# A graph network's attention loop: other flags, another engine for the shared weight, another order of set-up

## The edit

The flag that a column has no neighbour among the upper rows is now made from the degree (`no_upper`, 512 where it is so) and serves both the shared logit and the extra count; the flag of a column without any neighbour (`empty`) is made for four tiles at once. The rounded weighted h (`g_hi`) moves from ScalarE to GpSimd, directly behind the scaled h, and three small steps on the gate weights come later there. On TensorE the second row of logits, the second half of h and the upper self product move into the tile loop, and the upper products lag four tiles. ScalarE and VectorE have parts of the first normalization in another order.

```diff
@@ -343,19 +343,25 @@
                 pool.wait_ge(const_ready, 5)
                 pool.tensor_tensor(ws1[:], head_in[:, WS:WS + D], ident[:], ALU.add).then_inc(ws1_ready, 1)
 
+                def weigh_high(t):
+
+                    pool.wait_ge(weight_ready, t + 1)
+                    pool.tensor_scalar(g_hi[:, t, :], h[:, t, :], weight[:, t:t + 1], 1.0, ALU.mult, ALU.mult)\
+                        .then_inc(g_hi_ready, 1)
+
                 for t in range(1, AHEAD):
                     mark_absent(t)
                 for t in range(NT):
                     scale_h(t)
+                    weigh_high(t)
                     if t + AHEAD < NT:
                         mark_absent(t + AHEAD)
-                    if t == 4:
+                    if t == 5:
                         add_gates()
-                    if t == 5:
+                    if t == 6:
                         subtract_gates()
-                    if t == 6:
                         round_w()
-                        round_u()
+                round_u()
                 split_w()
 
                 def first_deviation(u):
...
@@ -441,34 +447,21 @@
                 def round_low(t):
                     act.activation(adjT[:, t, 0:H], adj_in[:, t, 0:H], ACT.Identity).then_inc(scalar_low_ready, 1)
 
-                def weigh_high(t):
-
-                    act.wait_ge(weight_ready, t + 1)
-                    act.activation(g_hi[:, t, :], h[:, t, :], ACT.Identity, scale=weight[:, t:t + 1])\
-                       .then_inc(g_hi_ready, 1)
-
                 copy_row(0)
                 round_high(0)
                 copy_h(0)
                 round_high(1)
                 exponentials(0)
                 round_high(2)
+                exponentials(1)
                 copy_row(1)
-                exponentials(1)
-                weigh_high(0)
                 round_high(3)
                 exponentials(2)
-                weigh_high(1)
                 copy_h(1)
-                round_high(4)
-                exponentials(3)
-                weigh_high(2)
-                for t in range(4, NT):
+                for t in range(3, NT):
                     if t + 1 < NT:
                         round_high(t + 1)
                     exponentials(t)
-                    weigh_high(t - 1)
-                weigh_high(NT - 1)
                 for t in FIRST_SCALAR_ROUNDS:
                     round_low(t)
 
...
@@ -481,27 +474,30 @@
                         i = act.activation(x1[:, t, :], y0(t), ACT.Identity, bias=nmr[:, t:t + 1], scale=yrs[:, t:t + 1])
                     i.then_inc(x1_ready[u], 1)
 
-                def norm_input(u):
-                    act.wait_ge(nmr_ready[u], 1)
-                    act.wait_ge(hN_hi_ready[u], 2)
-                    norm(u, 0)
-                    act.wait_ge(first_hN_hi_ready[u], 2)
-                    norm(u, 1)
+                def norm_input(u, p):
+                    if p == 0:
+                        act.wait_ge(nmr_ready[u], 1)
+                        act.wait_ge(hN_hi_ready[u], 2)
+                    else:
+                        act.wait_ge(first_hN_hi_ready[u], 2)
+                    norm(u, p)
 
                 def copy_input(u):
                     act.wait_ge(x1T_in_psum[u], 1)
                     act.activation(x1T[u][:], bC[u][:], ACT.Identity).then_inc(h_ready[u], 2)
 
+                norm_input(0, 0)
                 act.wait_ge(yT_in_psum, 1)
                 act.wait_ge(all_empty_ready, 1)
                 for p in range(2):
                     act.activation(yT[:, part(p)], yT_psum[:, part(p)], ACT.Identity, bias=all_empty[:])\
                        .then_inc(yT_ready, 1)
-                norm_input(0)
+                norm_input(0, 1)
                 for t in SCALAR_ROUNDS:
                     round_low(t)
                 copy_input(0)
-                norm_input(1)
+                norm_input(1, 0)
+                norm_input(1, 1)
                 copy_input(1)
 
                 def round_m(u, n):
...
@@ -598,20 +594,20 @@
                     dve.scalar_tensor_tensor(out=own_logit[:, c], in0=c_raw[:, c], scalar=ALPHA, in1=c_raw[:, c],
                                              op0=ALU.mult, op1=ALU.min).then_inc(own_logit_ready, 1)
 
-                def own_absent(t):
+                def mark_no_upper(t):
 
 
                     c = slice(t, t + 1)
                     dve.wait_ge(deg_ready, t + 1)
-                    dve.tensor_scalar(c_absent[:, c], deg[:, c], 0.0, ABSENT, ALU.is_le, ALU.mult)\
-                       .then_inc(c_absent_ready, 1)
+                    dve.tensor_scalar(no_upper[:, c], deg[:, c], 0.0, float(H), ALU.is_le, ALU.mult)\
+                       .then_inc(no_upper_ready, 1)
 
                 def own_logits(t):
 
                     dve.wait_ge(own_logit_ready, t % HT // 2 + 1)
-                    dve.wait_ge(c_absent_ready, t + 1)
-                    dve.tensor_scalar(nlogit[:, t, H:H + 1], c_absent[:, t:t + 1], own_logit[:, t % HT:t % HT + 1], None,
-                                      ALU.add).then_inc(c_col_ready, 1)
+                    dve.wait_ge(no_upper_ready, t + 1)
+                    dve.tensor_scalar(nlogit[:, t, H:H + 1], no_upper[:, t:t + 1], ABSENT / H,
+                                      own_logit[:, t % HT:t % HT + 1], ALU.mult, ALU.add).then_inc(c_col_ready, 1)
 
                 def logits(t):
 
...
@@ -622,18 +618,19 @@
                                              1.0, nlogit[:, t, H:H + 1], ALU.add, ALU.min, nmax[:, t:t + 1])\
                        .then_inc(logit_ready, 1)
 
-                def mark_empty(t):
+                def mark_empty(half):
+
+
+                    dve.wait_ge(logit_ready, half * HT + HT)
+                    dve.tensor_scalar(empty[:, tiles(half)], nmax[:, tiles(half)], ABSENT / 2, 1.0, ALU.is_ge, ALU.mult)\
+                       .then_inc(empty_ready, 1)
+
+                def extras(t):
 
 
                     c = slice(t, t + 1)
-                    dve.wait_ge(logit_ready, t + 1)
-                    dve.tensor_scalar(empty[:, c], nmax[:, c], ABSENT / 2, float(H), ALU.is_ge, ALU.mult)\
-                       .then_inc(empty_ready, 1)
-
-                def extras(t):
-                    c = slice(t, t + 1)
-                    dve.wait_ge(empty_ready, t + 1)
-                    dve.tensor_scalar(extra[:, c], deg[:, c], -1.0, empty[:, c], ALU.add, ALU.add)\
+                    dve.wait_ge(no_upper_ready, t + 1)
+                    dve.tensor_scalar(extra[:, c], deg[:, c], no_upper[:, c], -1.0, ALU.add, ALU.add)\
                        .then_inc(extra_ready, 1)
 
                 def totals(t):
...
@@ -664,30 +661,32 @@
 
                 leaky_row(0)
                 leaky_own(0)
-                own_absent(0)
+                mark_no_upper(0)
+                extras(0)
                 own_logits(0)
                 for t in range(NT + 2):
-                    now, one, two = t < NT, 1 <= t <= NT, t >= 2
+                    now, one, two, more = t < NT, 1 <= t <= NT, t >= 2, t + 1 < NT
                     if now:
                         logits(t)
+                    if t == 2:
+                        leaky_row(1)
                     if t == 0:
                         leaky_own(1)
-                    if t == 2:
-                        leaky_row(1)
-                    if now:
-                        mark_empty(t)
+                    if t == HT - 1:
+                        mark_empty(0)
+                    if t == NT - 1:
+                        mark_empty(1)
                     if one:
                         totals(t - 1)
-                    if now:
-                        extras(t)
+                    if more:
+                        mark_no_upper(t + 1)
                     if one:
                         invert(t - 1)
-                    if t + 1 < NT:
-                        own_absent(t + 1)
+                    if more:
+                        extras(t + 1)
+                        own_logits(t + 1)
                     if one:
                         shared_weight(t - 1)
-                    if t + 1 < NT:
-                        own_logits(t + 1)
                     if two:
                         weigh_low(t - 2)
 
...
@@ -737,20 +736,23 @@
                     norm_high(u, 0)
                     if u == 0:
                         dve.wait_ge(all_empty_in_psum, 1)
-                        dve.tensor_scalar(all_empty[:], all_empty_psum, 1.0 / H, None, ALU.mult)\
+                        dve.tensor_scalar(all_empty[:], all_empty_psum, 1.0, None, ALU.mult)\
                            .then_inc(all_empty_ready, 1)
                     norm_high(u, 1)
-                    if u == 0:
-                        for t in VECTOR_ROUNDS:
-                            dve.tensor_copy(adjT[:, t, 0:H], adj_in[:, t, 0:H]).then_inc(vector_low_ready, 1)
-                    dve.wait_ge(hN_hi_ready[u], 2)
```

(52 more changed lines are left out.)

## What the kernel has to compute

```python
# one attention layer, then five gated steps, each with a residual and a layernorm
h = x @ others_weight                        # 1024 x 128 for each batch entry
e = u1[:, idx1] + u2[:, idx2]                # u1 = h @ a1, u2 = h @ a2
e = jnp.where(e >= 0, e, ALPHA * e)
att = jnp.where(adj > 0, e, NEG_BIG)
att = jax.nn.softmax(att, axis=1)            # over the rows, for each column k
out = jnp.einsum('bik,bkl->bil', att, h) + x @ self_weight
x = _layernorm(x + out)
# five steps of: m = adj @ h; gates z, r from m and h; h = (1 - z) * h + z * tanh(...)
x = _layernorm(x + h_after_five_steps)
```

## The kernel as it stood

| what | before |
|---|---|
| median of 3 runs | 127.81 us (127.77 to 128.93) |
| the profiled execution | 127.57 us, span 125.5 us |
| PE busy in the span | 113.8 us (91%) |
| DVE / ACT / POOL busy | 77.0 / 67.9 / 54.2 us |
| granted clock of the 8 cores | 0.985 to 0.993 |
| PE / DVE / ACT / POOL busy in 20 to 25 us | 4.52 / 4.93 / 4.94 / 2.97 us |
| PE / DVE / ACT / POOL busy in 15 to 20 us | 2.93 / 4.89 / 4.73 / 1.98 us |
| copy of a row of logits, ACT L423 | 0.58 us |
| leaky shift of a row of logits, DVE L589 | 0.70 us |
| copy of a half of h, ACT L433 | 0.59 us |
| empty flag of one tile, DVE L630 | 0.15 us |
| scaled h of tiles 0, 1, 2 starts, POOL L338 | 15.95, 18.16, 20.05 us |

### Its profile

The page is one execution under the profiler, slowest core; times in us unless marked ns, Lnnn a source line. Parts: engine busy times, 40 slices in busy tenths (PEclk is TensorE's granted clock), DMA queues, the critical chain, the costliest instruction groups (busy, mean ns, idle before and its releaser), DMA issues.

```text
span 125.5 us, 1777 instructions; the slowest of 8 cores (124.5 to 125.5 us)
## 1 busy us (share of the span) xinstructions
PE 113.8 (91%) x568; PEld 89.5 (71%) x568; DVE 77.0 (61%) x242; ACT 67.9 (54%) x145; POOL 54.2 (43%) x78
## 2 busy tenths in 40 slices
PE   6989849889998899999999999999999999999920
PEld 6968638868865576867777687776877668788910
DVE  0208499997787367762478714796137962289680
ACT  4012999978984376721577314774237651464241
POOL 3005154677828603492042930419504099540470
PEclk9999999999999999999999999999999999999995
DMA  4899997000000000000000000000000000000005
GB/s 47 142 316 292 339 315 283 8 0 0 3 0 8 0 0 0 0 3 0 0 0 0 5 0 0 0 0 0 0 0 0 5 0 0 0 0 0 0 0 167
DMA packets 2600, 6.07 MB, mean 48 GB/s; under 512 B 416, under 2 KB 1312, under 8 KB 2592
## 3 DMA queue, kind: packets, MB, share of 16 engines
q1 hardware_dynamic: 2448, 5.90, 16.3%
q10 hardware_dynamic: 144, 0.07, 0.2%
HBM read 5.44 MB, written 0.52 MB: 48 GB/s over the span
## 4 chain that ended last, share of the span: by engine, by line
PE 59%; DVE 9%; DMA 8%; issue 8%; POOL 6%; ACT 6%; SPq 2%; DVEq 0%; POOLq 0%; ACTq 0%
PE bank L977 25%; DMA adj_in<-adj_turned 8%; PE bank L986 5%; PE bank L990 5%; PE bank L987 5%; PE bank L1035 4%; PE bank L929 3%; DVE hT L780 3%; POOL absent L295 3%; DVE bank L776 3%; PE bank L1027 2%; PE bank L1022 2%; PE bank L1023 2%; POOL hs L338 2%; ACT x L481 2%
## 5 line engine op out<-in xcount | busy, mean ns | idle before, releaser
L977 PE MATMUL bank<-adjT,hN_hi 128*128 128x512 f32 x80 | 23.0, 401 | 0.3 <-DVE hN_hi L721 0.3
L977 PE MATMUL bank<-adjT,hN_lo 128*128 128x512 f32 x80 | 22.5, 403 | 0.4 <-DVE hN_lo L727 0.4
L387 POOL TENSOR_TENSOR adj_in<-adj_in,hT 128x512 f32<-128x512 f32 x6 | 7.8, 1296 | 29.0 <-ACT adj_in L522 29.0
L977 PEld LDWEIGHTS bank<-adjT,hN_lo 128*128 128x128 f32 x80 | 14.5, 188 | 3.8 <-DVE hN_lo L727 0.9
L977 PEld LDWEIGHTS bank<-adjT,hN_hi 128*128 128x128 f32 x80 | 14.6, 188 | 3.6 <-issue 0.7
L757 DVE TENSOR_TENSOR m_lo<-bank,m_hi 128x512 fp32r<-128x512 f32 x10 | 6.9, 688 | 12.3 <-ACT m_hi L509 12.3
L513 ACT ACTIVATE adj_in<-bank,bias 128x512 f32<-128x512 f32 x10 | 6.9, 689 | 10.9 <-PE bank L990 9.4
L509 ACT ACTIVATE m_hi<-bank 128x512 fp32r<-128x512 f32 x10 | 6.0, 599 | 12.1 <-PE bank L977 12.1
L986 PE MATMUL bank<-m_hi,gate_hi 128*128 128x512 f32 x29 | 12.4, 427 | 0.0
L929 PE MATMUL bank<-hs,prob 128*128 128x128 f32 x64 | 9.3, 288 | 3.0 <-POOL hs L338 2.8
L990 PE MATMUL bank<-m_lo,gate_hi 128*128 128x512 f32 x29 | 11.5, 398 | 0.0
(11 more groups left out here) (135 smaller groups left out, 243.3 us busy)
## 6 DMA issues: line engine op xcount, KB each, us to landing
adj_in<-adj_turned SPq DMA_DIRECT2D x8, 512.0 KB, 10.4
xT<-x_turned SPq DMA_DIRECT2D x1, 512.0 KB, 6.7
gate_in<-gate_w SPq DMA_DIRECT2D x1, 512.0 KB, 13.7
out<-adj_in SPq DMA_DIRECT2D x3, 128.0 KB, 2.2
head_in<-head SPq DMA_DIRECT2D x1, 128.0 KB, 7.6
head_in<-head SPq DMA_DIRECT2D x1, 65.0 KB, 2.5
out<-adj_in ACTq DMA_DIRECT2D x1, 64.0 KB, 2.0
out<-adj_in SPq DMA_DIRECT2D x1, 64.0 KB, 2.0
```

The lines of the kernel that those rows point to most:

```text
L387: pool.tensor_tensor(rest[u], rest[u], before(n)[u][:], ALU.mult).then_inc(rest_ready[u], 1)
L977: i = pe.matmul(bM[o][:], part[k][:, q, :], adjT[:, k * HT + q, cols(o)], start=(first and part is parts[0] and q == 0), stop=(last and pa ...
```

## On the chip

New time over old: 1.0563, so slower.

| what | before | after |
|---|---|---|
| median | 127.97 us (4 runs) | 135.63 us (4 runs, 134.66 to 136.44) |
| ratio of the fast runs | | 1.0563, 95% interval 1.0449 to 1.0676: slower |
| slowest core's span in the profiled execution | 125.5 us | 132.9 us |
| spans of the 8 cores | 124.5 to 125.5 us | 128.8 to 132.9 us |
| granted clock of the 8 cores | 0.985 to 0.993 | 0.941 to 0.972 |

The account below looks back on a forecast made before the run. The tile loop was taken as bound by VectorE's program order. Ring 3.9, faster periods -0.3 and GpSimd 0.5 make 4.1; tail 1.3 and normalization -0.5 give 4.9 us more: 132.6 us, from 130.6 to 134.2.

Parts of the forecast that it names:

- The ring of in-order queues: Set-up products moved into the tile loop on TensorE make ScalarE and VectorE wait; minimum of tile 4 plus 3.9 us.
- the longer tail of upper products: Behind the last eight products on TensorE: ten shared and six flag products, about 3.5 us, instead of six and four: plus 1.3.
- the earlier normalization: First normalization on ScalarE comes earlier and gives back about 0.5 us.
- the granted clock: Risk outside the sum: TensorE's longer idle stretches might cost it granted clock, making the time longer; no size given.
- the minimum of tile 4: VectorE's shifted minimum in the tile loop, forecast to start near 24.4 us, not 20.53: plus 3.9.
- The second scaled h: Held by the second row of logits, its copy and shift; forecast near 19.5 us, not 18.16.
- The faster loop: Tile loop on VectorE without the one-column flag, about 0.08 us less a tile; four faster periods give back 0.3 us.
- GpSimd's added work ahead of the last scaled h: The weight and two gate steps on GpSimd ahead of the last scaled h add 0.5 us.

## Review

### Why the direction was right and the size too small

The forecast was 132.6 us, from 130.6 to 134.2 (4.9 us on 127.8 would be 132.7), and the change took 135.63. It is slower for two reasons: waits that go round through the in-order queues, about 4 us, and TensorE's clock, which fell to its lower level in and around these waits, about 3.2 us.

**The ring of in-order queues is the main cause, as forecast.** It was said that the second row of logits behind the first tile's products, and the second half of h behind the second tile's, would hold ScalarE and VectorE. With the moved set-up products put back ahead of the loop the changed kernel took 127.25 us, 0.9972 of the kernel before, against a ratio of 1.0563 for the change. With two of them moved and nothing else changed the kernel before took 132.42 us, ratio 1.0415, and its one core without the lower clock in the loop needed 129.3 us, where the cores of the kernel before need 124.5 to 125.5. The new flags, the weight on GpSimd, the longer tail of upper products and the earlier normalization together cost nothing while there is no ring. Whether they and the third moved product cost something on top of it is open: the ratios 1.0415 and 1.0563 are 1.9 us apart, and their intervals just overlap.

**The step that failed: the granted clock was named as a risk and given no price in the sum.** TensorE lost clock in the loop, and every product of the sum had been priced at full clock. In the changed kernel the clock of the slowest core was 0.58 in 15 to 20 us, 0.60 in 25 to 30 and 0.72 in 30 to 35, where it had been 1.00; 0.50 is 1.2 GHz, 1.00 is 2.4 GHz. At the lower level the eight lower products of a tile took 2.08 us and not 1.16. With idle products in TensorE's waits the same program took 131.77 us at a ratio of 1.0313, and its clock stayed at 1.00 in the loop: against 127.45 us the ratios 1.0563 and 1.0313 differ by 3.2 us, which are the clock, and the other 4.0 are the waits at full clock, with the tail and less what the change gives back. How the two parts divide is known to about 1.5 us, by the intervals of the two ratios. The forecast rise of 4.9 us had counted just this second part and put it 0.9 us too high.

The Trainium skill, "TensorE: Matmul & The Clock Gate", section "HAM oscillation — how this bites in real kernels", describes a kernel that alternates bursts of products with waits and falls back to the lower clock in each. The rows of this case agree in part: three cores of the changed kernel kept 1.00 until 18.5 to 19.3 us and fell behind the ring's first wait, and the slowest core fell at 26 us behind the second, but its first fall, at 12.4 us, stands ahead of the loop.

**Where the clock struck: in the ring and behind it.** From the first scaled h to the minimum of tile 4 the slowest core took 10.92 us (14.24 to 25.16). With the idle products it was 9.18 us (14.11 to 23.29), so 1.7 us of the clock lie in the ring itself. From the minimum of tile 7 to the end of the last lower products it took 6.97 us (30.15 to 37.12), with the idle products 5.06 (28.28 to 33.34): 1.9 us are a backlog on TensorE, which ran at 1.2 GHz up to 32.8 us, just when VectorE was giving a tile every 1.66 us. The two make 3.6 of the 3.7 us between the spans of these two cores (132.9 and 129.2).

**The times of the ring were near, in part by luck.** The second scaled h was forecast at 19.5 us and came at 20.29, the minimum of tile 4 at 24.4 and came at 25.16. Both hold products at half clock, which the forecast had at full clock. From the first scaled h to the minimum of tile 4 the forecast had 9.6 us: at full clock it is 9.18, and the changed kernel took 10.92.

**The smaller terms.** The faster loop was to give back 0.3 us, for four periods. There are three from tile 4 to tile 7, and each is 1.66 us and not 1.89, so it gave 0.7. GpSimd's added work ahead of the last scaled h was to cost 0.5 us. From the minimum of tile 7 to the end of that scaled h it is 3.86 us (30.15 to 34.01) against 3.02 before (26.19 to 29.21), so 0.8. On the slowest core this is hidden, as the products of this scaled h began only at 35.98, behind the backlog; with the idle products or the set-up ahead of the loop it shows in full (5.06 against 4.23 us before).

**The tail and the normalization.** From the end of the last lower products to the first adjacency products it was 2.05 us (30.42 to 32.47) and is 3.41 (37.12 to 40.53): 1.4 more, forecast 1.3. From there to the first rounding of m it was 9.92 us (32.47 to 42.39) and is 9.30 (40.53 to 49.83): 0.6 less, forecast 0.5. But the 0.6 came with the long tail and not with the new order of the normalization: with the set-up ahead of the loop and the upper products only one tile behind, the new order still in place, the two stretches took 2.49 and 9.85 us. So that term had the right size for another reason. With the 6.7 us by which the last lower products end later (37.12 against 30.42) the sum is 6.7 + 1.4 - 0.6 = 7.5, and the spans differ by 132.9 - 125.5 = 7.4 us. So what lies behind, the five steps, adds nothing.

### What to carry to other kernels

Before independent work is moved behind a wait on an in-order engine, follow its result through the program order of every engine that reads it: here a 1.15 us product placed behind the first tile's wait stopped three engines for 2.2 to 2.8 us at full clock and 3.9 to 4.6 us at half clock, and its 1.05 us neighbour for 2.1 to 2.7 more. Then ask what the wait does to TensorE's clock: a stall that leaves TensorE idle may have to be priced twice, once for the wait and once for products at half speed. These cost little where the other engines are late anyway (0.7 us on one core), and much where they stand inside the ring or where the others have just caught up (3.6 us on the slowest core). Here the set-up products belonged ahead of the wait.

### What was not expected of the hardware

In the changed kernel the slowest core lost clock before the ring had held anything: 0.68 in 12 to 13 us, with TensorE busy without a break in 10 to 12, but only 0.40, 1.00 and 0.60 us in the three microseconds from 7 to 10, when it waited for x and the weights to land. Two more cores fell as early (at 10.7 and 11.8 us). So did two cores (at 10.9 and 11.8 us) of the kernel with the set-up ahead of the loop and the short lag, which has no ring, and none of the kernel before. It may be that the time at which the loads land decides it; with one traced execution of each kernel that is not shown.

The same loss of clock can cost much or little. Core 5 of the changed kernel, busy from 7 us on, kept 1.00 until 18 us and lost it (0.50 in 19 to 25) behind the ring's first long wait. From the first scaled h to the end of the last lower products it took 19.9 us (12.92 to 32.83), against 19.2 with the idle products (14.11 to 33.34) and 22.9 on the slowest core (14.24 to 37.12), which had the lower clock from 12.4 to 19.2 and from 26.0 to 32.8 us. Its span was 128.8 us against 132.9.

Idle products made a kernel faster by about 3.2 us: 17 products of ones with ones in TensorE's waits brought the clock of the slowest core from 0.58 to 1.00 in 15 to 20 us, and the spread of the cores from 128.8 to 132.9 us down to 128.1 to 129.2 us. No core of that execution had the lower clock in the loop.

The same program gets different clocks on different cores. In the kernel with the set-up products put back, two cores at 0.993 took 123.3 and 123.7 us and one at 0.968 took 126.0 us. On that core the clock was 0.50 from 20 to 25 us, behind a wait of 1.87 us of TensorE for a scaled h, which had itself waited for a DMA. This is one part of why a loop that is 0.2 us a tile faster on VectorE left the time almost where it was (ratio 0.9972); the other is that GpSimd (0.8 us) and the tail (1.4 us, less the 0.6 that come back behind it) take back 1.6 of the 2.6 us on a core at full clock too. That its slowest core would have matched the others at full clock was not tried.
